# One weight-spreading product a group instead of four, in a fused expert and FFN kernel

## The edit

In the two expert matrices and in `w_down`, the rows of the experts are laid out anew on the host: partition `p` of each of the chunks 1 to 4 belongs to expert `p mod 8`, so each chunk holds 16 rows of every expert, and the spread weights are the same for all four chunks. `sel_w` shrinks from 512 columns to 128 (the transfer of `select` with it), and TensorE makes one spread a group, which `times_weight` reads four times. The calls on GpSimd, ScalarE, VectorE and TensorE stand in another order.

```diff
-SEL_W, SEL_P, LAST_B1, SEL_COLS = (sum((EC * 128, HID, HID)[:i]) for i in range(4))
+SEL_W, SEL_P, LAST_B1, SEL_COLS = (sum((128, HID, HID)[:i]) for i in range(4))
...
-        sel_w = sb("sel_w", [128, EC * 128], f32r)
+        sel_w = sb("sel_w", [128, 128], f32r)
...
             def times_weight(g, c):
-                dve.wait_ge(wb_ready, EC * g + c)
+                dve.wait_ge(wb_ready, g + 1)
...
-            def weight(g, c):
-                i = EC * g + c
-                if c == 1:
-                    pe.wait_ge(w_row_ready, g + 1)
-                if i == 1:
+            def weights(g):
+                pe.wait_ge(w_row_ready, g + 1)
+                if g:
+                    pe.wait_ge(h_done, EC * g)
+                else:
                     pe.wait_ge(sel_w_ready, 1)
                     pe.wait_ge(gate_ready, EC)
-                else:
-                    pe.wait_ge(h_done, i - 1)
-                t_.matmul(w_bank[:, :], sel_w[:, (c - 1) * 128:c * 128], group(w_row, g),
-                          start=True, stop=True).then_inc(wb_ready, 1)
+                t_.matmul(w_bank[:, :], sel_w[:, :], group(w_row, g), start=True, stop=True).then_inc(wb_ready, 1)
...
     def columns(w):
-        return arr(w).transpose(1, 0, 2).reshape(D, E * M)
+        return arr(w).reshape(E, D, EC, 128 // E).transpose(1, 2, 3, 0).reshape(D, E * M)
...
-    w_down = np.concatenate([arr(L0_cond_sw_down), arr(L0_cond_w_down).reshape(E * M, D)], 0)
+    w_down = np.concatenate([arr(L0_cond_sw_down), arr(L0_cond_w_down).reshape(E, EC, 128 // E, D)
+                             .transpose(1, 2, 0, 3).reshape(E * M, D)], 0)
...
-    expert_of = np.tile(np.repeat(np.eye(E, dtype=np.float32), M, axis=1), (2, 1))
+    expert_of = np.tile(np.eye(E, dtype=np.float32), (2, 128 // E))
```

The order of TensorE's calls, where it differs early on (the lists of the other engines change in the same way):

```diff
             conditions()
+            first_hi(0, 0)
             first_hi(0, 1)
-            first_hi(0, 0)
-            route_group(0)
             first_lo(0, 0)
-            give_condition()
-            first_hi(1, 1)
             first_lo(0, 1)
             first_hi(1, 0)
+            first_hi(1, 1)
+            route_group(0)
+            first_lo(1, 1)
             first_lo(1, 0)
-            first_lo(1, 1)
+            give_condition()
+            up(0, 2)
             gate(0, 2)
             gate(0, 3)
-            up(0, 2)
+            route_group(1)
             gate(0, 4)
-            route_group(1)
-            route_group(2)
             up(0, 3)
             up(0, 4)
             gate(1, 0)
+            route_group(2)
             route_group(3)
             up(1, 0)
-            weight(0, 1)
             gate(1, 1)
             up(1, 1)
-            weight(0, 2)
+            weights(0)
             up(1, 2)
             gate(1, 2)
-            weight(0, 3)
+            up(1, 3)
             down(0, 0)
             gate(1, 3)
-            weight(0, 4)
             down(0, 1)
...
```

More of the change, by code:

```diff
@@ L288, in _ @@
             h_low(0, 4)
+            h_low(1, 0)
+            later_low(1)
             spread_weights(1)
-            later_low(1)
-            h_low(1, 0)
+            blocks()
+            h_low(1, 1)
             spread_weights(2)
-            h_low(1, 1)
             h_low(1, 2)
@@ L296, in _ @@
             h_low(1, 4)
-            blocks()
-            spread_weights(3)
             later_low(2)
@@ L301, in _ @@
             h_low(2, 1)
+            spread_weights(3)
             h_low(2, 2)
@@ L415, in _ @@
             win_high(2)
+            gates(0, 0)
             win_high(3)
+            x_high(1)
             own_logits1(0)
-            x_high(1)
-            gates(0, 0)
+            win_high(4)
             gates(0, 1)
-            win_high(4)
             x_high(2)
+            gates(0, 2)
             exp1(0)
-            gates(0, 2)
             x_high(3)
@@ L427, in _ @@
             gates(0, 4)
+            own_logits1(1)
+            later_high(0)
             experts()
-            own_logits1(1)
+            gates(1, 0)
             own_logits1(2)
-            gates(1, 0)
-            later_high(0)
+            gates(1, 1)
+            h_high(0, 0)
             own_logits1(3)
-            h_high(0, 0)
-            gates(1, 1)
             h_high(0, 1)
@@ L438, in _ @@
             h_high(0, 2)
+            h_high(0, 3)
+            gates(1, 3)
+            later_high(1)
             exp1(1)
-            gates(1, 3)
-            h_high(0, 3)
             h_high(0, 4)
             gates(1, 4)
-            later_high(1)
+            later_high(2)
             h_high(1, 0)
@@ L447, in _ @@
             y_high(0)
-            b1_high()
             gates(2, 1)
@@ L451, in _ @@
             gates(2, 2)
-            h_high(1, 1)
+            b1_high()
             exp2(0)
             gates(2, 3)
+            h_high(1, 1)
+            gates(2, 4)
             h_high(1, 2)
             h_high(1, 3)
-            gates(2, 4)
+            gates(3, 0)
             h_high(1, 4)
-            gates(3, 0)
             h_high(2, 0)
             pen_rows(0)
+            gates(3, 1)
+            relus(0, 0)
+            h_high(2, 1)
             y_high(1)
[L463 to L467, removed]
             relus(0, 1)
             h_high(2, 2)
+            gates(3, 2)
+            own_logits2(1)
+            relus(0, 2)
             h_high(2, 3)
+            relus(0, 3)
+            h_high(2, 4)
             exp2(1)
-            relus(0, 2)
-            h_high(2, 4)
-            relus(0, 3)
+            y_high(2)
             h_high(3, 0)
-            gates(3, 2)
-            y_high(2)
+            h_high(3, 1)
+            h_high(3, 2)
+            own_logits2(2)
             gates(3, 3)
-            h_high(3, 1)
-            own_logits2(2)
             pen_rows(1)
-            h_high(3, 2)
+            gates(3, 4)
             exp2(2)
             relus(1, 0)
+            h_high(3, 3)
             relus(1, 1)
-            gates(3, 4)
-            h_high(3, 3)
+            h_high(3, 4)
             relus(1, 2)
-            h_high(3, 4)
-            pen_rows(2)
             relus(1, 3)
             y_high(3)
+            pen_rows(2)
+            own_logits2(3)
             relus(2, 0)
+            exp2(3)
             relus(2, 1)
-            own_logits2(3)
-            exp2(3)
             relus(2, 2)
+            relus(2, 3)
             pen_rows(3)
-            relus(2, 3)
             relus(3, 0)
@@ L752, in _ @@
             clear_warm()
+            x0_low()
+            win0_low()
             router1_high()
-            x0_low()
             router1_low()
             router2_high()
-            win0_low()
+            times_up(0, 0)
             condition()
+            ranks()
             turn_logits1(0)
-            router2_low()
-            ranks()
             route(0, 0)
-            times_up(0, 0)
             route(0, 1)
             route(0, 2)
+            route(0, 3)
             times_up(0, 1)
-            route(0, 3)
             route(0, 4)
@@ L771, in _ @@
             route(0, 7)
+            times_up(0, 2)
             route(0, 8)
             route(0, 9)
-            times_up(0, 2)
             route(0, 10)
+            times_up(0, 3)
             route(0, 11)
@@ L784, in _ @@
             route(0, 19)
+            router2_low()
             route(0, 20)
             turn_weights(0)
-            times_up(0, 3)
             times_up(0, 4)
             turn_logits1(1)
+            times_up(1, 0)
             turn_logits1(2)
-            times_up(1, 0)
+            times_up(1, 1)
             times_weight(0, 1)
+            times_weight(0, 2)
+            times_weight(0, 3)
             turn_logits1(3)
+            times_up(1, 2)
             route(1, 0)
-            times_weight(0, 2)
             route(1, 1)
@@ L798, in _ @@
             route(1, 3)
-            times_weight(0, 3)
+            times_weight(0, 4)
             route(1, 4)
-            times_up(1, 1)
             route(1, 5)
+            times_up(1, 3)
             route(1, 6)
             route(1, 7)
-            times_weight(0, 4)
             route(1, 8)
@@ L812, in _ @@
             route(1, 14)
+            times_up(1, 4)
             route(1, 15)
             route(1, 16)
+            y_low(0)
             route(1, 17)
-            times_up(1, 2)
+            times_up(2, 0)
             route(1, 18)
@@ L820, in _ @@
             turn_weights(1)
[L821 to L825, removed]
             turn_weights(2)
-            turn_weights(3)
             pick(0, 0)
-            times_up(2, 1)
             pick(0, 1)
             pick(0, 2)
-            times_weight(1, 2)
-            times_up(2, 2)
+            times_up(2, 1)
             pick(0, 3)
+            times_weight(1, 1)
             pick(0, 4)
             pick(0, 5)
+            pick(0, 6)
@@ L837, in _ @@
+            times_weight(1, 2)
             times_weight(1, 3)
-            pick(0, 6)
             pick(0, 7)
             pick(0, 8)
+            times_up(2, 2)
```

(151 more changed lines are left out.)

## The program it belongs to

```python
topk_w, topk_idx = jax.lax.top_k(softmax(logits), 2)       # 8 experts, M = 64 each
topk_w = topk_w / (topk_w.sum(-1, keepdims=True) + 1e-20)
gp = leaky(einsum('th,ehm->etm', x, w_gate))
up = einsum('th,ehm->etm', x, w_up)
y_all = einsum('etm,emh->eth', gp * up, w_down)
y = (y_all[topk_idx, arange(T)[:, None], :] * topk_w[..., None]).sum(1)
y = y + leaky(x @ sw_gate) * (x @ sw_up) @ sw_down         # the shared expert
...
prob = softmax(y @ w_router + b_router); mask = top 4 of 16 blocks
out = x + einsum('neb,ebd,ne->nd', relu(y @ w1 + b1), w2, mask) + b2
```

## The kernel as it stood

| | before |
|---|---|
| median of 3 runs | 88.67 us (88.0 to 90.88) |
| the profiled execution's own time | 88.1 us |
| its span | 86.1 us |
| PE busy | 81.3 us (95%), 350 matmuls |
| PEld busy | 63.8 us (74%) |
| DVE busy | 65.6 us (76%), 215 instructions |
| ACT busy | 57.8 us (67%), 129 instructions |
| POOL busy | 43.6 us (51%) |

### Its profile

One profiled execution on the slowest core, in us unless ns is written; L12 is line 12 of the kernel. 1 busy time (PEld: TensorE's weight loads), 2 busy tenths in 40 slices (PEclk: granted clock), 3 DMA queues, 4 the chain that ended last, 5 costly groups with the idle time before them and its releaser, 6 DMA issues.

```text
span 86.1 us, 1302 instructions
## 1 busy us (share of the span) xinstructions
PE 81.3 (95%) x350; PEld 63.8 (74%) x350; DVE 65.6 (76%) x215; ACT 57.8 (67%) x129; POOL 43.6 (51%) x49
## 2 busy tenths in 40 slices
PE   5999999899999999999999999998999999999960
PEld 4747778576788888887888688885788888687950
DVE  0046799998999989997397897877897395983980
ACT  0568989997894686657998384789707874338600
POOL 7419795489792996659698769142540000000000
PEclk9999999999999999999999999999999999999999
DMA  0899950000000000000000000000000300200015
GB/s 19 199 343 399 403 210 0 0 0 4 0 0 8 4 0 0 0 0 0 0 0 0 0 0 8 0 4 0 0 0 0 122 0 0 92 30 0 8 61 183
DMA packets 2743, 4.51 MB, mean 52 GB/s; under 512 B 433, under 2 KB 1329, under 8 KB 2737
## 3 DMA queue, kind: packets, MB, share of 16 engines
q1 hardware_dynamic: 2160, 4.00, 12.8%
q10 hardware_dynamic: 576, 0.43, 1.7%
HBM read 3.38 MB, written 1.05 MB: 51 GB/s over the span
## 4 chain that ended last, share of the span: by engine, by line
PE 75%; DVE 8%; ACT 7%; DMA 5%; issue 2%; DVEq 0%
PE bank L930 12%; PE bank L932 11%; PE bank L931 11%; PE bank L1019 5%; PE bank L1014 5%; PE bank L1013 5%; DMA x_raw<-x_t 5%; PE bank L1056 5%; PE bank L1003 4%; PE bank L1067 3%; PE bank L1073 3%; PE bank L1068 3%; ACT own L344 2%; DVE gu L619 2%; ACT x_hi L319 1%
## 5 line engine op out<-in xcount | busy, mean ns | idle before, releaser
L237 POOL TENSOR_TENSOR h_lo<-h,h_hi 128x512 fp32r<-128x512 f32 x19 | 24.5, 1300 | 10.5 <-ACT h_hi L365 10.4
L930 PE MATMUL bank<-x_hi,win_hi 128*128 128x512 f32 x36 | 14.4, 401 | 0.3 <-DVE gu L619 0.3
L356 ACT ACTIVATE act_g<-bank 128x512 f32<-128x512 f32 x20 | 11.8, 597 | 3.7 <-PE bank L932 3.4
L931 PE MATMUL bank<-x_hi,win_lo 128*128 128x512 f32 x36 | 14.1, 392 | 0.0
L365 ACT ACTIVATE h_hi<-h 128x512 fp32r<-128x512 f32 x20 | 12.6, 630 | 2.3 <-DVE h L627 2.2
L932 PE MATMUL bank<-x_lo,win_hi 128*128 128x512 f32 x36 | 14.1, 391 | 0.0
L393 ACT ACTIVATE r_hi<-bank 128x512 fp32r<-128x512 f32 x16 | 9.2, 597 | 5.0 <-PE bank L1056 4.2
L636 DVE SCALAR_TENSOR_TENSOR r_lo<-bank,r_hi 128x512 fp32r<-128x512 f32 x16 | 10.7, 683 | 2.2 <-ACT r_hi L393 2.2
L627 DVE TENSOR_TENSOR h<-bank,gu 128x512 f32<-128x512 f32 x16 | 10.9, 683 | 0.9 <-PE bank L1003 0.9
L619 DVE TENSOR_TENSOR gu<-bank,act_g 128x512 f32<-128x512 f32 x16 | 10.8, 677 | 0.5 <-ACT act_g L356 0.5
L930 PEld LDWEIGHTS bank<-x_hi,win_hi 128*128 128x128 f32 x36 | 6.8, 188 | 3.2 <-issue 2.1
(11 more groups left out here) (122 smaller groups left out, 165.6 us busy)
## 6 DMA issues: line engine op xcount, KB each, us to landing
x_raw<-x_t SPq DMA_DIRECT2D x4, 256.0 KB, 6.6
sel_sb<-select SPq DMA_DIRECT2D x1, 768.0 KB, 7.2
out<-x_raw SPq DMA_DIRECT2D x3, 256.0 KB, 2.1
w_raw<-w_t SPq DMA_DIRECT2D x2, 256.0 KB, 7.9
win_raw<-w_in ACTq DMA_DIRECT2D x3, 128.0 KB, 4.5
wdn_raw<-w_down SPq DMA_DIRECT2D x1, 320.0 KB, 7.7
win_raw<-w_in SPq DMA_DIRECT2D x2, 128.0 KB, 4.2
out<-x_raw SPq DMA_DIRECT2D x2, 128.0 KB, 2.0
```

The lines of the kernel that those rows point to most:

```text
L237: p.tensor_tensor(h_lo[g % 2][:, c, :], h[g % 2][:, c, :], h_hi[g % 2][:, c, :].bitcast(f32), ALU.subtract).then_inc(h_lo_ready, 1)
L356: a.activation(act_g[:, c, :], g_bank(g, c)[:, :], ACT.Prelu, alpha=LEAK).then_inc(gate_ready, 1)
L930: t_.matmul(dst, w_hi, m_hi, start=True, stop=False)
L931: t_.matmul(dst, w_lo, m_hi, start=False, stop=False)
```

## Measured

New time over old: 0.947, so faster.

The changed kernel takes 83.64 us (median of 4 runs, 83.54 to 83.83); the kernel before, run again beside it, 89.37 us (4 runs, 88.0 to 90.88). The ratio is 0.947, 95% interval 0.940 to 0.954: faster by 5.3%. The profiled executions took 88.1 and 83.69 us, their spans are 86.1 and 81.6 us: 4.5 us to explain.

The account below looks back on a forecast made before the run. TensorE's stream of matmuls was taken to set the time: twelve places of 0.23 us give 2.8 us, less 0.1 us for side effects, so 88.67 becomes 86.0 us. It said 85.8 us, 84.7 to 87.4 in 8 of 10 cases.

Parts of the forecast that it names:

- TensorE's stream sets the time, and a spread is worth its place of 0.23 us, 2.8 us for twelve: TensorE from 10 us on: busy nearly without a break, so twelve spreads fewer at 0.23 us each save 2.8 us.
- The new order was put, with the other side effects, at a loss of 0.1 us: Whole kernel: delayed weights, VectorE's limited room and spreads waiting for four multiplications together take back 0.1 us.
- the predicted 86.0: Median time: 88.67 us less a net gain of 2.7 us; with the starting points about equally good, 85.8 us was said.
- VectorE, nearly full until 30 us, becomes the limit and eats the gain, 88.4 us: Until 30 us: VectorE limits, late routing opens TensorE gaps of about 2.5 us; 88.4 us, chance of within 2% 0.17.
- The later routing product delays the weights a little, and other work fills that: First routing product, behind more gate and up work: weights slightly late, TensorE fills with gate, up and shared-expert work.
- A spread now waits for all four multiplications of the group before: Spreads on TensorE: each waits for VectorE's four multiplications of the group before; counted within the 0.1 us taken back.

Follow-up runs that it names:

- new head alone: One spread a group in the order of before, with only the head's calls (TensorE's up to up(1, 0)) in the new order: 89.58 us, ratio 1.007.
- new tail alone: The changed kernel with the heads of TensorE's, VectorE's and ScalarE's lists in the order of before, all behind them new: 85.44 us, ratio 0.958.

## Review

### Why the prediction was wrong

The main cause of the measured 5.3%: TensorE's stream lost twelve matmuls (2.7 us) and, by the new order, more than half of its breaks (3.3 us before, 1.4 after); the first hardly pays without the second. A break is time between the starts of two matmuls beyond the usual 0.227 us. The times:

| | order of before | new order |
|---|---|---|
| four spread products a group | 88.8 us | 86.28 us (three of four are repeats of the first, without a wait) |
| one spread a group | 88.07 us | 83.64 us |

- **TensorE's stream sets the time, and a spread is worth its place of 0.23 us, 2.8 us for twelve.** Right in the changed kernel: making each spread's product four times there costs 2.64 us. Wrong in the order of before, where one spread a group alone gave 0.7 us (88.07 us): the breaks rose from 3.3 to 5.7 us. The largest wait, 0.8 us before a penalty product, ended a run of eight ScalarE copies of 2.84 us behind a router product; fewer matmuls in between made it longer. Up to 0.5 us of the rise has another cause, a late first routing product (the last section).
- **The new order was put, with the other side effects, at a loss of 0.1 us.** This is the step that failed. The prediction saw in the order only a small delay of the weights, and it read TensorE's stream as busy nearly without a break (10.00 of 10 us in two stretches), so it gave a better order no gain. But a matmul lasts 0.39 us at a spacing of 0.227, which hides breaks up to 0.16 us, and the two visible holes, before the matmuls at 16.5 and 59.1 us, were not counted; the stretch with the second, 50 to 60 us, was not among those it read. Added up, the breaks came to 3.3 us before and 1.4 after. With four spread products a group the new order stood at 86.28 us against 88.8; with one, at 83.64 against 88.07, 4.4 us less. With the 1.9 us of breaks taken off, the predicted 86.0 would have become 84.1 us, near the measured 83.64.
- **VectorE, nearly full until 30 us, becomes the limit and eats the gain, 88.4 us.** This was the way to the other side, and it comes near to what one spread a group did in the order of before, 88.07 us. It wasn't VectorE alone: TensorE waited there for VectorE, ScalarE and GpSimd in turn, at the end of chains that cross the engines. The new order kept that from happening, and the prediction gave it no part in this. In the changed kernel VectorE was busy 8.83 us of the 10 from 40 to 50 us, against 7.63 before, and TensorE did not wait for it.
- **The later routing product delays the weights a little, and other work fills that.** Right. GpSimd starts the first `w_row` at 16.9 us after against 15.9 before, and TensorE doesn't wait. It hangs on the rest of the list: with the new order in the head alone (up to the first product of chunk 0 of group 1) TensorE waited 1.0 us for these weights and 1.1 us for ScalarE a little later, and the kernel took 89.58 us.
- **Where the order acts.** With one spread a group: order of before 88.07 us, new head alone 89.58, new tail alone 85.44, both 83.64. Most of its worth lies behind the head: from 20 us on the breaks come to 3.9 us with the order of before, 1.2 with the new tail alone and 0.7 with both. The head's sign depends on the tail: alone it costs 1.5 us, with the new tail it gives 1.8. Moving one gate product ahead of the penalty products, into the largest wait, left the time at 88.08 us, because the wait came back 2 us later. Which of the moved calls in the tail matter was not tried, so how the tail gets its gain is not shown beyond these sums.
- **A spread now waits for all four multiplications of the group before.** The prediction named this wait, and in the changed kernel's trace TensorE never stands at it. What it didn't see is that twelve waits between TensorE and VectorE go away. In the kernel before they cost TensorE next to nothing, 0.03 us over all sixteen spreads, but it takes an order that leaves room for them. With four true spreads in the new order, in places chosen by hand, TensorE waited 4.9 us for multiplications, the granted clock fell to 0.50 behind the longest of these waits, and the kernel took 95.58 us. What the best order for four spreads would give stays open.

### What to carry to other kernels

Work taken out of the fullest engine's list pays its place only if what is left still covers the other engines' chains; where the lists are fixed by hand, cut and reorder together: here the cut alone gave 0.7 us of 2.7. For a pipelined engine add up the time between starts beyond the spacing: a busy share of 95% here went with 3.3 us of breaks before and 1.4 after. When one wait is filled and the time stands still, follow the chain past it to where it closes before moving another call.

### What the runs showed of the hardware

A small VectorE operation took four times as long when it started just behind a GpSimd one. In the kernel before, VectorE made the low part of the router's weights (line 714) ahead of GpSimd's first subtraction. VectorE, then GpSimd, from the timeline:

```profile
6.21 0.18 DVE L714 TENSOR_TENSOR wt_hl<-small_sb,wt_hl 128x32 fp32r<-128x32 f32 x1
6.31 0.73 DVE L718 CAST wr_hl<-small_sb 128x64 fp32r<-128x64 f32 x1
```

```profile
6.24 2.43 POOL L226 TENSOR_TENSOR win_lo<-win_raw,win_hi 128x256 fp32r<-128x256 f32 x3 [3.07 <-ACT win_hi L323]
```

With one spread a group in the order of before it came behind it:

```profile
6.30 0.75 DVE L714 TENSOR_TENSOR wt_hl<-small_sb,wt_hl 128x32 fp32r<-128x32 f32 x1
```

```profile
6.27 2.35 POOL L226 TENSOR_TENSOR win_lo<-win_raw,win_hi 128x256 fp32r<-128x256 f32 x3 [3.10 <-ACT win_hi L323]
```

The operation ends at 7.05 us, as the first of the three subtractions does (6.27 + 2.35 / 3 = 7.05), and the routing product that needs it starts at 7.15 instead of 6.49 us. So an order of the two starts that differs by 0.03 us went with 0.66 us at the routing product. In the kernel before, the cast behind it (line 718) is the slow one, 0.73 us; in the other it starts after the subtraction and takes 0.18. The Trainium skill states in "SBUF — State Buffer", under SBUF: two separate sides, that VectorE and GpSimd share a pair of ports as an exclusive lock, and that a VectorE operation with two SBUF inputs is blocked for the whole of a GpSimd operation that reads SBUF and has begun; the rows of line 714 agree. In the changed kernel the two small operations take 0.72 and 0.67 us and TensorE has its first gate and up products to do ahead of the routing one. It would fit this that the changed kernel's four runs lie within 0.3 us and those of before, at a granted clock of 1.00, between 88.0 and 89.3 us, but no run set this cause apart from others.

TensorE's clock fell behind a long wait. With four true spreads in the new order TensorE started nothing from 60.90 to 64.07 us, and the granted clock was 0.50 from 64 to 66 us and 0.65 from 66 to 68, with matmuls 0.43 us apart until 67.2 us; from 68 us on it was 1.00 again and they stood 0.23 us apart. Shorter waits in the same trace, up to 0.8 us, left it at 1.00.
